# Nine main slots instead of eight, four passed ones instead of six, and a new order of loads at both ends

**Trace summary.** How to read it: one execution, slowest core, us unless ns; L and a number is a source line. 1 busy time by engine, 2 the same in 40 slices (tenths; PEclk the granted TensorE clock), 3 DMA queues, 4 the chain that set the end, 5 groups by cost and what they waited for, 6 DMA issues and landing times. The chain is left out here.

```text
span 500.1 us, 6751 instructions
## 1 busy us (share of the span) xinstructions
PE 460.5 (92%) x2628; PEld 254.5 (51%) x2628; DVE 450.2 (90%) x361; ACT 422.1 (84%) x227; POOL 134.6 (27%) x131
## 2 busy tenths in 40 slices
PE   5979799999999999999999999999999999999570
PEld 2445355555555555555555555555555555555330
DVE  4758789999989999999999999999999999899474
ACT  2488969999798989979889989989899989888954
POOL 1011042333322322233332322233332233134220
PEclk9999899999999999999999999999999999999977
DMA  7999999999999999999999999999999999999997
GB/s 304 424 422 424 427 424 428 414 389 408 431 429 420 407 405 409 418 429 378 433 425 399 424 429 389 431 424 425 420 407 427 426 411 427 425 425 425 428 427 323
DMA packets 24428, 206.84 MB, mean 414 GB/s; under 512 B 3296, under 2 KB 3296, under 8 KB 12512
## 3 DMA queue, kind: packets, MB, share of 16 engines
q1 hardware_dynamic: 12352, 103.95, 50.9%
q0 software_dynamic: 7168, 51.38, 24.5%
q10 hardware_dynamic: 4896, 51.38, 24.3%
HBM read 103.95 MB, written 102.76 MB: 413 GB/s over the span
## 5 line engine op out<-in xcount | busy, mean ns | idle before, releaser
L454 PE MATMUL conv<-packed,signs 128*128 128x392 f16 x2304 | 413.1, 335 | 21.6 <-DVE packed L316 11.4
L454 PEld LDWEIGHTS conv<-packed,signs 128*128 128x128 f16 x2304 | 222.5, 98 | 201.5 <-issue 37.3
L633 POOL TENSOR_SCALAR main<-main,t 128x1568 f32<-128x1568 f32 x58 | 94.9, 1636 | 285.0 <-DVE packed L316 279.3
L331 DVE SCALAR_TENSOR_TENSOR main<-conv,t,main 128x1568 f32<-128x1568 f32 x64 | 118.2, 1848 | 5.7 <-PE conv L464 5.2
L323 DVE SCALAR_TENSOR_TENSOR main<-low_conv,t,main 128x1568 f32<-128x1568 f16 x64 | 117.9, 1843 | 4.0 <-ACT low_conv L526 4.0
L526 ACT ACTIVATE low_conv<-conv 128x1568 f16<-128x1568 f32 x64 | 94.1, 1470 | 28.0 <-PE conv L454 27.8
L568 ACT ACTIVATE high<-main,t 128x3136 f32<-128x3136 f32 x32 | 93.1, 2908 | 15.3 <-DVE main L338 15.3
L590 ACT ACTIVATE main<-main,t 128x3136 f32<-128x3136 f32 x30 | 87.0, 2900 | 2.9 <-DVE main L338 2.2
L316 DVE TENSOR_TENSOR packed<-upper,lower 128x1680 f16<-128x1680 f16 x64 | 66.2, 1034 | 7.6 <-issue 0.9
L338 DVE TENSOR_SCALAR main<-main,t 128x3136 f32<-128x3136 f32 (+1 forms) x37 | 67.6, 1828 | 1.4
L534 ACT ACTIVATE upper<-main,t 128x1624 f16<-128x1624 f32 x31 | 50.9, 1641 | 19.3 <-DMA main<-x 18.9
(11 more groups left out here) (43 smaller groups left out, 20.5 us busy)
## 6 DMA issues: line engine op xcount, KB each, us to landing
main<-x SPq DMA_DIRECT2D x31, 1568.0 KB, 13.2
out<-main ACTq DMA_DIRECT2D x30, 1568.0 KB, 12.6
pass<-x SPq DMA_DIRECT2D x32, 784.0 KB, 13.1
main<-x SPq DMA_DIRECT2D x32, 784.0 KB, 10.1
out<-high POOLq DMA_DIRECT2D x32, 784.0 KB, 8.6
out<-pass POOLq DMA_DIRECT2D x32, 784.0 KB, 11.6
out<-main ACTq DMA_DIRECT2D x4, 784.0 KB, 5.2
main<-w SPq DMA_DIRECT2D x2, 576.0 KB, 8.5
```

The source lines that it names most:

```text
L331: nc.vector.scalar_tensor_tensor(out=x_up, in0=bank_view(buffers(k, n)[0]), scalar=gain[:, k:k + 1], in1=x_up, op0=ALU.mult, op1=ALU.add). ...
L454: ins = nc.tensor.matmul(conv[b][:, chunk * BANK:chunk * BANK + CHUNK], signs[k][:, tap * P:(tap + 1) * P], window[:, :, 0:SIDE], start=(t ...
L633: return nc.gpsimd.tensor_scalar(part, part, high[:, 1:2], low[:, 1:2], ALU.min, ALU.max)
```

**Timings so far.**

| what | value |
|---|---|
| time, median of 3 (lowest to highest) | 503.79 us (502.46 to 505.46) |
| the profiled execution's own time, and its span | 501.85 us, 500.1 us |
| busy: PE, DVE, ACT, POOL | 460.5, 450.2, 422.1, 134.6 us |
| DMA | 206.84 MB, mean 414 GB/s |
| SP's wait in L223 for a store of a main tile | 157.8 us in total, 24 times |
| SP's wait in L238 for the high copy | 240.0 us in total, 32 times |

**Reference program.**

```python
x_act, x_idle = (x[:, :P], x[:, P:])                 # P = 128
residual = x_act
out = bn(bconv3x3(x_act, w1, stride=1), bn1...)      # signs of the data, signs of the weights
out = hardtanh(out + residual)
x_idle = x_idle + move0_bias[None, :, None, None]
out = channel_shuffle(jnp.concatenate([out, x_idle], axis=1))
x_act2, x_idle2 = (out[:, :P], out[:, P:])
residual = x_act2
out = bn(bconv3x3(x_act2, w2, stride=1), bn2...)
out = hardtanh(out + residual)
x_idle2 = x_idle2 + move1_bias[None, :, None, None]
out = channel_shuffle(jnp.concatenate([out, x_idle2], axis=1))
```

**Change tried.** There are nine main and four passed tiles (the same room). Passed channels 0 to 3 are first loaded into the halves of main tiles 7 and 8, and stored from there; images 7 and 8 are loaded into these tiles after that. Eight passed channels are loaded at the start, after three more images. Channels 26 to 31 of the passed ones go into halves of the main tiles of images 23, 24 and 25. Parameters are loaded behind the first half image. The mixed channels of images 0 to 2 are loaded by ACT's queue, the others by SP's. The tables of steps are changed to fit.

```diff
-MAIN_SLOTS = 8
+MAIN_SLOTS = 9
-PASS_SLOTS = 6
+PASS_SLOTS = 4
 AHEAD = 3
-AHEAD_AT_START = 5
-PASS_AT_START = 4
+MIXES_AT_START = 3
+EARLY = 4
+LATE = 6
...
+def borrowed_slot(n):
+    if n < EARLY:
+        return MAIN_SLOTS - EARLY // 2 + n // 2, n % 2
+    late = n - (IMAGES - LATE)
+    return None if late < 0 else (IMAGES - MAIN_SLOTS + late // 2, late % 2)
-PASS_LOADS = {1: (4, 5), 2: (6,), 3: (7, 8), 4: (9,), 5: (10,), 7: (11,), 8: (12,), 10: (13,), 11: (14,),
-    13: (15,), 15: (16,), 16: (17,), 18: (18,), 19: (19,), 21: (20,), 23: (21,), 24: (22,), 26: (23,),
-    27: (24,), 28: (25,), 29: (26, 27), 30: (28, 29), 31: (30, 31)}
+PASS_LOADS = {3: (8,), 4: (9,), 5: (10,), 6: (11,), 7: (12,), 8: (13,), 10: (14,), 12: (15,), 13: (16,),
+    15: (17,), 17: (18,), 18: (19,), 20: (20,), 22: (21,), 23: (22,), 25: (23,), 27: (24,), 28: (25,),
+    29: (26, 27), 30: (28, 29), 31: (30, 31)}
...
-            sp.dma_start(par[:, :], params).then_inc(s_par, 16)
...
             def load_pass(n):
-                slot, turn = n % PASS_SLOTS, n // PASS_SLOTS
-                if turn:
-                    sp.wait_ge(pass_out[slot], turn * 16)
+                tile, loaded, stored, turn = pass_place(n)
+                if n >= IMAGES - LATE:
+                    home = borrowed_slot(n)[0]
+                    sp.wait_ge(main_out[home % MAIN_SLOTS], home // MAIN_SLOTS * 16 + 16)
+                elif turn:
+                    sp.wait_ge(stored, turn * 16)
...
             sp.dma_start(main[0][:, 0:split], first[:, :, 0:split]).then_inc(s_first, 16)
+            sp.dma_start(par[:, :], params).then_inc(s_par, 16)
...
-            for c in range(2, AHEAD_AT_START):
-                load_act(0, c, reused=False)
-                load_pass(c - 2)
-            load_pass(PASS_AT_START - 1)
+            load_act(0, 2, reused=False)
+            load_pass(0)
+            load_act(0, 3, reused=False)
+            load_pass(1)
+            sp.wait_ge(s_signs[0], 1)
+            sp.wait_ge(s_signs[1], 1)
+            load_pass(2)
+            load_act(0, 4, reused=False)
+            load_pass(3)
+            load_pass(4)
+            load_act(0, 5, reused=False)
+            load_pass(5)
+            load_act(0, 6, reused=False)
+            load_pass(6)
+            load_pass(7)
...
-                if leaving is not None:
+                if leaving is not None and leaving >= MIXES_AT_START:
                     load_mix(it, c - 1)
+                if 2 <= c < 2 + EARLY // 2:
+                    sp.wait_ge(borrowed_out[2 * c - 4], 16)
+                    sp.wait_ge(borrowed_out[2 * c - 3], 16)
+                    load_act(it, MAIN_SLOTS - EARLY // 2 + c - 2, reused=False)
+                ahead = c + AHEAD
+                if image(it, ahead) is not None and ahead >= MAIN_SLOTS:
+                    load_act(it, ahead)
                 for n in PASS_LOADS.get(c, ()):
                     load_pass(n)
-                ahead = c + AHEAD_AT_START - 1 if c < MAIN_SLOTS - AHEAD else c + AHEAD
-                if image(it, ahead) is not None and c > 0 and not (c < MAIN_SLOTS - AHEAD and ahead >= MAIN_SLOTS):
...
-                    load_act(it, ahead, reused=ahead >= MAIN_SLOTS)
...
+                if leaving is not None and leaving < MIXES_AT_START:
+                    act_engine.wait_ge(moved, leaving + 1)
+                    act_engine.dma_start(main[leaving][1::2, :], mixed_channels(leaving)).then_inc(mix_in[leaving], 16)
```

More of the change, by code:

```diff
@@ L107, in high_slot @@
 def high_slot(it, c):
-    return c % HIGH_SLOTS, it * (MAIN_SLOTS // HIGH_SLOTS) + c // HIGH_SLOTS
-PASS_LOADS = {1: (4, 5), 2: (6,), 3: (7, 8), 4: (9,), 5: (10,), 7: (11,), 8: (12,), 10: (13,), 11: (14,),
-    13: (15,), 15: (16,), 16: (17,), 18: (18,), 19: (19,), 21: (20,), 23: (21,), 24: (22,), 26: (23,),
-    27: (24,), 28: (25,), 29: (26, 27), 30: (28, 29), 31: (30, 31)}
-PASS_ADDS = {1: (0, 1), 2: (2, 3), 3: (4, 5, 6), 4: (7,), 5: (8,), 6: (9,), 7: (10,), 9: (11,), 10: (12,),
-    12: (13,), 13: (14,), 15: (15,), 17: (16,), 18: (17,), 20: (18,), 21: (19,), 23: (20,), 25: (21,),
-    26: (22,), 28: (23,), 29: (24,), 30: (25,), 31: (26, 27), 32: (28, 29), 33: (30, 31)}
+    return c % HIGH_SLOTS, c // HIGH_SLOTS
+def borrowed_slot(n):
[6 more added lines that the diff above has]
+    29: (26, 27), 30: (28, 29), 31: (30, 31)}
+PASS_ADDS = {1: (0, 1, 2), 2: (3, 4), 3: (5, 6, 7), 5: (8,), 6: (9,), 7: (10,), 8: (11,), 9: (12,),
+    10: (13,), 12: (14,), 14: (15,), 15: (16,), 17: (17,), 19: (18,), 20: (19,), 22: (20,), 24: (21,),
+    25: (22,), 27: (23,), 29: (24,), 30: (25,), 31: (26, 27), 32: (28, 29), 33: (30, 31)}
 def binary_block(nc, x, w1, w2, params, out):
@@ L182, in binary_block @@
         pass_out = [sem(f"pass_out{s}") for s in range(PASS_SLOTS)]
+        borrowers = [n for n in range(IMAGES) if borrowed_slot(n)]
+        borrowed_in = {n: sem(f"borrowed_in{n}") for n in borrowers}
+        borrowed_out = {n: sem(f"borrowed_out{n}") for n in borrowers}
         s_lanes0 = sem("s_lanes0")
@@ L203, in rows, with pass_place @@
             return tile[:, first * pitch:(first + count) * pitch]
+        def pass_place(n):
+            if borrowed_slot(n):
+                home, half = borrowed_slot(n)
+                return rows(main[home % MAIN_SLOTS], half * HROWS, HROWS), borrowed_in[n], borrowed_out[n], 0
+            slot, turn = n % PASS_SLOTS, (n - EARLY) // PASS_SLOTS
+            return pass_tile[slot][:, :], pass_in[slot], pass_out[slot], turn
         def bank_view(k):
@@ L209, in chunk_view, with mixed_channels @@
             return ap.rearrange("p (c n) -> p c n", n=CHUNK)
+        def mixed_channels(n):
+            return x[n:n + 1, P:P + HALF, :].rearrange("o i q -> (o i) q")
         block = ctx.enter_context(nc.Block())
@@ L225, in load_pass @@
             def load_pass(n):
-                slot, turn = n % PASS_SLOTS, n // PASS_SLOTS
-                if turn:
-                    sp.wait_ge(pass_out[slot], turn * 16)
+                tile, loaded, stored, turn = pass_place(n)
[4 more added lines that the diff above has]
+                    sp.wait_ge(stored, turn * 16)
                 src = x[n:n + 1, P + HALF:2 * P, :].rearrange("o i (h q) -> (o i h) q", h=2)
-                sp.dma_start(pass_tile[slot][:, :], src).then_inc(pass_in[slot], 16)
+                sp.dma_start(tile, src).then_inc(loaded, 16)
             def load_mix(it, c):
[L234 to L238, removed]
+                n, slot = image(it, c), main_slot(it, c)[0]
+                sp.wait_ge(moved, n + 1)
+                sp.dma_start(main[slot][1::2, :], mixed_channels(n)).then_inc(mix_in[slot], 16)
             first = x[0:1, 0:P, :].rearrange("o (a i) q -> (o i) a q", a=2)
@@ L255, in _ @@
                 leaving = image(it, c - 1)
-                if leaving is not None:
+                if leaving is not None and leaving >= MIXES_AT_START:
                     load_mix(it, c - 1)
+                if 2 <= c < 2 + EARLY // 2:
[5 more added lines that the diff above has]
+                    load_act(it, ahead)
                 for n in PASS_LOADS.get(c, ()):
                     load_pass(n)
-                ahead = c + AHEAD_AT_START - 1 if c < MAIN_SLOTS - AHEAD else c + AHEAD
-                if image(it, ahead) is not None and c > 0 and not (c < MAIN_SLOTS - AHEAD and ahead >= MAIN_SLOTS):
-                    if ahead == MAIN_SLOTS - 1:
-                        sp.wait_ge(s_signs[0], 1)
-                        sp.wait_ge(s_signs[1], 1)
-                    load_act(it, ahead, reused=ahead >= MAIN_SLOTS)
             for s in range(HIGH_SLOTS):
@@ L270, in _ @@
             for s in range(PASS_SLOTS):
-                sp.wait_ge(pass_out[s], 16 * len(range(s, IMAGES, PASS_SLOTS)))
+                sp.wait_ge(pass_out[s], 16 * len(range(EARLY + s, IMAGES - LATE, PASS_SLOTS)))
+            for n in borrowers:
+                sp.wait_ge(borrowed_out[n], 16)
             for s in range(MAIN_SLOTS):
-                sp.wait_ge(main_out[s], 16 * (IMAGES // MAIN_SLOTS + in_halves(IMAGES - MAIN_SLOTS + s)))
+                sp.wait_ge(main_out[s], 16 * sum(1 + in_halves(n) for n in range(s, IMAGES, MAIN_SLOTS)))
         @block.vector
@@ L577, in _ @@
                 for n in PASS_ADDS.get(c, ()):
[L578 to L581, removed]
+                    tile, loaded, _, turn = pass_place(n)
+                    act_engine.wait_ge(loaded, turn * 16 + 16)
+                    nc.scalar.activation(tile, tile, ACT.Identity, bias=pass_add).then_inc(pass_added, 1)
                 done = image(it, c - 4)
@@ L638, in store_high, with store_pass @@
                 pool.dma_start(dst, high_tile[slot][1::2, :]).then_inc(high_out[slot], 16)
-            def store_pass(n, slot):
+            def store_pass(n):
+                tile, _, stored, _ = pass_place(n)
                 dst = out[n:n + 1, :, 3, :].rearrange("o i (h q) -> (o i) h q", h=2)
```

(4 more changed lines are left out.)

**After the run.** Run time stayed within half a per cent, down by 0.46%.

| | before | after |
|---|---|---|
| median of 16 runs (lowest to highest) | 503.24 us (501.99 to 505.46) | 501.27 us (499.69 to 502.28) |
| ratio, 95% interval | | 0.9954 (0.9941 to 0.9968) |
| the profiled execution's own time | 501.85 us | 502.28 us |

The kernel became faster by 0.46%, about 2.3 us. The two profiled executions do not show this: the one of before is 1.4 us under its median, the one of after 1.0 us over it. So the two traces are read for what each kernel does, and a sum of the difference needs more traces, which the experiments give.

What follows compares the result with a forecast made beforehand. DMA traffic was taken to bound the kernel from about 5 to about 490 us. Perhaps 1.5 us at the end and 0.4 us at the start, together about 1.9 us, take 503.8 to 501.9 us, range 498 to 505.5.

Steps and rivals of the forecast that it cites:

- 1.5 us at the end: Last 10 us: 2.7 us of DMA time is empty; a compute chain that arrives earlier can take perhaps 1.5 us.
- 0.4 us at the start: Start of the kernel: taking the parameters' issue out ahead of the first load gives 0.4 us.
- the bound: From about 5 to about 490 us: DMA traffic binds, share 0.97 or more; the change moves the same 206.84 MB.
- this possibility: Busy DMA windows: a gain from what engines lose while busy, mean 414 GB/s against about 425 in many; no time given.
- Waits in the middle "should mostly shrink": Middle of the run: ACT's and DVE's waits for loads, 18.8 us in 350, mostly shrink, but not worth their length.
- The strongest way to the other side: Start: SP's queue waits for slower stores, images 7 and 8 come late, convolutions stall some 4 us: 507 us; slower, 0.15.
- The mixed channels of the first images in a queue of their own: Start: takes away their wait behind other loads, 12 us from issue to use, DVE idle 2.87 us; not worth its length.

**Why the prediction was right, and where its account was not.**

The forecast was 501.9 us against a measured 501.27, faster by 0.4% against 0.46%. That the number came so near is luck: its two terms, 1.5 us at the end and 0.4 us at the start, are not what the runs show, and the gain came from a place to which the sum gave nothing. What was right is the bound: the kernel is limited by its DMA traffic, 206.84 MB in both, with a mean DMA share of 1.01 from 5 to 490 us in both traces, so shorter waits of the issuing queue or of the convolutions are not worth their length.

**The main cause is the ninth main tile, in the middle of the run.** With eight, the load of an image had to wait for the store of the image eight before it (157.8 us of such waits in all), and in the stretch looked at, from 295 to 320 us, went out 7.3 us behind the mixed channels ahead of it; with nine it never waits (in the same stretch 0.5 us behind). The queue's wait for ACT's copy, ahead of the mixed channels, grew from 240.0 to 339.7 us in exchange. When this tile was made useless by adding the old wait to the new kernel, with the passed channels issued ahead of that wait as in the old kernel, the kernel took 505.43 us, 1.0012 of before (0.9989 to 1.0035); the same kernel without that wait took 501.90 us, 0.9945 (0.9921 to 0.9968). All the other parts of the change together, the loss of two passed tiles included, thus bring no measurable gain.

**What it brings looks like throughput while the engines are busy.** The prediction named this possibility (a mean of 414 GB/s, many windows at 425) and gave it no microsecond; this is the term that its sum lacked. In both kernels there are stretches of about 5 us where loads in SP's queue have packets of 600 to 2,125 ns instead of 469, and the DMA share stays near 1. What packets over 600 ns took beyond 469 ns, summed and divided by 16 engines, is 9.5 us at the mean in three kernels that had no use of a ninth tile (the kernel before, the same with the parameters second, and the new one with the old wait added) and 6.9 us in four that had (the new kernel, and it with the parameters first, with four passed channels at the start, and with the passed channels issued ahead of the image): 2.6 us, the size of the gain. The ranges, 8.1 to 10.4 and 5.9 to 7.7 us, do not overlap. But there is one trace of each kernel, and the one with the least excess, 5.9 us, took 504.50 us, so this account is supported and not shown.

**The order of issue matters as well.** When the old wait was added and the passed channels were issued behind it, not ahead, the kernel took 516.47 us, with 705 slow packets against 301 in after, and 399 GB/s from 100 to 450 us against 418. Putting the passed channels back ahead of the wait gave 505.43 us. Against the kernel before on the same chip these are ratios of 1.0246 and 1.0012. That the order sets this loss of 11 us is shown by the pair. With the ninth tile in use the order of issue made no difference that can be told (501.90 us, 0.9945, against 501.27 us, 0.9954).

**Why packets are slow stays open.** A tempting account is that an image load is slow when it starts while SP's queue has run dry and only stores are moving. In the 516 us kernel 13 of 15 such loads had five or more slow packets. In the other seven kernels it was 17 of 36, against 34 of 125 image loads that started otherwise, and in after 27 of 29 loads of mixed channels start on a dry queue and only six were slow. So a dry queue is not enough, and no run tried it alone.

**The end: 1.5 us forecast, none found.** The step that failed said that a compute chain which arrives earlier fills part of the 2.7 us that the DMA engines stand idle in the last 10 us. The chain did not arrive earlier in the two traces: the load of the last image's mixed channels goes out at 464.98 us against 464.57 before, and the windows of the last 10 us show a DMA share of 0.93 and 0.55 against 0.88 and 0.58. From that issue to the last instruction both kernels take 35.5 us. The three variants of the new kernel that use the ninth tile take 35.2 to 36.5 us, so no shorter tail is seen there either; the load stands behind almost the same bytes (194.7 and 194.9 MB).

**The start: 0.4 us forecast, bytes moved forward, time not seen.** Issuing the parameters second lifted the first 5 us from 123 to 172 GB/s, 0.245 MB, or 0.6 us at 425 GB/s. Undoing it in the new kernel gave 501.52 us (0.9932, 0.9902 to 0.9962), doing it alone in the old one 504.32 us (0.9999, 0.9970 to 1.0028). Half a microsecond is inside both intervals, so this stays open, and with it the 0.4 us, for which the prediction had no row.

**Waits in the middle "should mostly shrink": right.** ACT's waits for image loads from 100 to 450 us went from 13.5 us to none, DVE's for mixed channels from 5.3 to 2.3 us, and PE was busy 347.4 instead of 343.9 us there. Of the two kernels that ran together, the one with the old wait had 10.2 and 4.9 us of these waits and the one without it 4.7 and 3.3 us, so they go with the ninth tile. The spans of the two profiled executions (500.5 us after, 500.1 us before) do not show the gain: the profiled execution of after was 1.0 us over its median, that of before 1.4 us under.

**The strongest way to the other side did happen in small.** The prediction feared that the early convolutions stall by some 4 us when tiles are lent out and loads queue up. From 50 to 100 us PE was busy 44.5 us instead of 47.0, and ACT waited 6.8 us for passed channels from 60 to 90 us where it had not waited at all. The middle made the matmuls up (21 more from 100 to 450 us). Whether time was lost is not shown: the DMA share was full, but from 75 to 100 us the rate was 400 GB/s against 421, and in the variant with the parameters first, with the same early loads, it was 425. With four passed channels at the start instead of eight, and images 5 to 8 loaded later, the time was 501.72 us (0.9981, 0.9954 to 1.0008), no better or worse than can be told.

**The mixed channels of the first images in a queue of their own.** Image 1's were used 10.3 us after their issue instead of 12.4, and DVE's wait of 2.87 us for them was gone. The rate of all queues together from 25 to 50 us was 421 GB/s against 423. The Trainium skill says in "DMA: Bandwidth & Descriptors", section "Issuing engines are not separate DMA queues", that DMAs of different issuing engines run on the same 16 engines and interleave there. The trace agrees: in these two traces another queue changed who was served first, not how much was moved. What this part alone is worth was not tried.

**The ceiling.** Undisturbed windows of 12.5 us between 75 and 450 us reach 425 to 434 GB/s in both kernels, and none is higher. The same page of the Trainium skill gives 425 GB/s for a 16 MB load in its section "Bandwidth". The trace agrees, with loads and stores mixed here.

**What to carry to other kernels.**

When the DMA share is full, do not stop there: compare the GB/s of such windows with the best one. The difference was 6 to 18 us of slow packets here, and the order of issue moved part of it (18.4 to 10.0 us in the pair that differs in order alone). A wait in the middle of an in-order load queue should have work queued ahead of it, or be removed with one more buffer: the order was worth 11 us in the kernel that waits, the buffer 3.4 us more, at the same bytes. And when one profiled execution per kernel shows no difference, check how far each is from its median before looking for a cause in the pair.

**What was not expected of the hardware.**

Windows of 12.5 us with a DMA share of 1.01 or 1.02 can move 367 GB/s or 433. The slow stretches are no noise from outside alone: in after and in two of its variants (parameters first; start as before) they come at nearly the same times, for instance at 260, 259 and 260 us, at 329, 328 and 329 us, and at 398, 397 and 398 us, each when the mixed channels of the same image (16, 21 and 26) and the image behind them start after SP's queue read under 20 GB/s for 2 us, so nearly stores alone. That is not sufficient: the mixed channels of images 19 and 24 started so too in after, and had no slow packet. Nor is it needed: in before, those of image 14 started while SP's queue read over 400 GB/s, and 38 of their 64 packets were slow. Nearly all of the slow packets are loads: 286 of 301 in after, 697 of 705 in the slowest kernel. Stores of the same size in after took 470 ns at the mean in POOL's queue.
